# Layer-norm statistics: sums over eight chunks on GpSimd, two matmuls with ones per tile

**Trace summary.** One profiled execution on the slowest core, in us unless ns is written; L12 is line 12 of the kernel. 1 busy time (PEld: TensorE's weight loads), 2 busy tenths in 40 slices (PEclk: granted clock), 3 DMA queues, 4 the chain that ended last, 5 costly groups with the idle time before them and its releaser, 6 DMA issues.

```text
span 5376.9 us, 97255 instructions; the slowest of 8 cores (5335.6 to 5376.9 us)
## 1 busy us (share of the span) xinstructions
PE 5188.7 (96%) x40899; PEld 4046.4 (75%) x41024; DVE 2434.5 (45%) x2977; ACT 1077.0 (20%) x1321; POOL 1152.3 (21%) x392
## 2 busy tenths in 40 slices
PE   6799998989999999999999999999999999999988
PEld 2488885434444448768888888888888888888877
DVE  4344443244544541126556512465565125655653
ACT  2222221033333321001221121112211211122121
POOL 0000000011111110116336300263362002533620
PEclk9899999999999999999999999999999999999999
DMA  8941102268888864344444444544444345444433
GB/s 173 128 76 48 40 25 79 94 208 293 267 289 265 283 235 154 126 133 150 150 152 154 165 143 161 176 150 150 153 153 165 143 163 174 149 151 153 152 134 126
DMA packets 187231, 845.21 MB, mean 157 GB/s; under 512 B 15024, under 2 KB 74416, under 8 KB 108208
## 3 DMA queue, kind: packets, MB, share of 16 engines
q1 hardware_dynamic: 156656, 704.76, 38.9%
q0 software_dynamic: 30144, 134.23, 10.2%
HBM read 729.88 MB, written 159.38 MB: 165 GB/s over the span
## 4 chain that ended last, share of the span: by engine, by line
PE 93%; DMA 3%; ACT 2%; DVE 1%; issue 1%; another core or an unknown queue 1%; SPq 0%; DVEq 0%; ACTq 0%
PE ps L1520 57%; PE ps L1478 16%; PE ps L1388 9%; PE ps L1454 4%; PE ps L1499 2%; PE ps L1402 2%; PE ps L1366 2%; ACT REG L1340 1%; DMA RAW<-wqo 1%; DMA XT<-x_ds 1%; DVE REG L1085 1%; PE ps L1375 1%; PE ps L1378 1%; DMA y<-STG 1%
## 5 line engine op out<-in xcount | busy, mean ns | idle before, releaser
L1520 PE MATMUL ps<-HL,SLAB 128*128 128x256 bf16 x29184 | 3197.3, 273 | 50.2 <-DVE HL L1052 31.2
L1520 PEld LDWEIGHTS ps<-HL,SLAB 128*128 128x128 bf16 x29184 | 2859.7, 98 | 387.8 <-issue 51.9
L1085 DVE TENSOR_TENSOR REG<-REG,ps 128x1024 f32<-128x1024 f32 x720 | 839.7, 1214 | 695.7 <-PE ps L1520 694.3
L821 POOL TENSOR_TENSOR TMP<-REG 128x2048 f32<-128x2048 f32 x126 | 570.2, 4526 | 2131.8 <-DVE HL L1052 1382.4
L1478 PE MATMUL ps<-ACTH,CHUNK 128*128 128x512 bf16 x2007 | 521.9, 380 | 16.9 <-ACT CHUNK L1282 14.8
L1321 ACT CAST HL<-TMP 128x2048 bf16<-128x2048 f32 x126 | 239.1, 1898 | 1486.2 <-PE ps L1520 1152.5
L1478 PE MATMUL ps<-ACTL,CHUNK 128*128 128x512 bf16 x2007 | 521.1, 380 | 2.2
L1052 DVE TENSOR_TENSOR HL<-TMP,HL 128x2048 bf16<-128x2048 f32 x126 | 362.4, 2876 | 222.2 <-ACT HL L1321 222.2
L821 POOL TENSOR_TENSOR TMP<-TMP,REG 128x2048 f32<-128x2048 f32 x90 | 446.8, 4965 | 13.5 <-POOL TMP L821 0.9
L1478 PEld LDWEIGHTS ps<-ACTH,CHUNK 128*128 128x128 bf16 x2048 | 200.7, 98 | 257.5 <-issue 16.9
L1478 PEld LDWEIGHTS ps<-ACTL,CHUNK 128*128 128x128 bf16 x2048 | 200.7, 98 | 242.7 <-issue 1.9
(11 more groups left out here) (124 smaller groups left out, 2833.1 us busy)
## 6 DMA issues: line engine op xcount, KB each, us to landing
SLAB<-hmix SPq DMA_DIRECT2D x312, 1024.0 KB, 5.0
hmix<-MADE POOLq DMA_DIRECT2D x64, 1280.0 KB, 11.9
HRAW<-h1c SPq DMA_DIRECT2D x64, 1024.0 KB, 9.5
HRAW<-h2c SPq DMA_DIRECT2D x64, 1024.0 KB, 9.5
SLAB<-w3b SPq DMA_DIRECT2D x56, 1024.0 KB, 4.8
SLAB<-w1b SPq DMA_DIRECT2D x55, 1024.0 KB, 5.0
SLAB<-w2b SPq DMA_DIRECT2D x55, 1024.0 KB, 4.9
hmix<-CHUNK POOLq DMA_DIRECT2D x96, 256.0 KB, 12.1
```

The lines of the kernel that those rows point to most:

```text
L821: gpsimd.tensor_tensor(TMP[m % 2][:], a, REG[st.src][:, b], ALU.add if sg > 0 else ALU.subtract,).then_inc(g_sum, 1)
L1085: vector.tensor_tensor(blk, blk, pair(g, h), ALU.add if sg > 0 else ALU.subtract,).then_inc(v_out, 1)
L1520: mm = tensor.matmul(dst, SLAB[buf][:, o, kc, :], HL[st.use % 3][:, k, kc], start=(k == 0 and kc == 0), stop=(k == 1 and kc == KC - 1))
```

**Starting point.**

| | before |
|---|---|
| median time | 5372.5 us |
| time of the profiled execution | 5378.63 us |
| its span (slowest core; cores 5335.6 to 5376.9) | 5376.9 us |
| TensorE busy | 5188.7 us (96%) |
| VectorE, ScalarE, GpSimd busy | 45%, 20%, 21% |
| share of TensorE in the chain that ended last | 93% |
| 120 to 180 us: TensorE busy, granted clock, DMA busy share | 16.54 us of 60, 0.62, 0.98 |
| 340 to 740 us, each 80 us: TensorE busy, granted clock, DMA busy share | 80.00 of 80, 1.00, 0.10 to 0.14 |

**Computes.**

```python
def _layernorm(x, axis=-1, eps=1e-5):
    m = jnp.mean(x, axis=axis, keepdims=True)
    v = jnp.var(x, axis=axis, keepdims=True)
    return (x - m) / jnp.sqrt(v + eps)

xn = _layernorm(x, axis=-1)
x = x + _L0_attn_ref(xn, Wq, Wk, Wv) + _L0_ffn_ref(xn, w1_w, w1_s, ..., w3_w, w3_s)
# attention: q, k, v = xn @ W.T; mem = cumsum(fft(k) * fft(v)); ifft(mem * conj(fft(q))).real
# feed-forward: silu(w1) * w2, two hidden 4096 x 4096 layers with gelu, then w3
```

**Modification.** GpSimd adds the eight chunks of XT into SX and those of XF in place, by halves, in three adds each; TensorE then multiplies ones with one chunk of sums for each of the two. GpSimd's program now issues three of its twelve copies, then the sums of a tile, and so on; after the twelfth copy and tile 3 come the sums of tiles 4 to 7. Each sum waits for its tile's load and, in XF, for ScalarE's square.

```diff
+    SX = at("SX", 200 * K1, [128, 4, TA], F32)
 ...
         def _(gpsimd):
+            def cast_copy(name, k):
+                _, src, dst, nch, _ = next(job for job in cast_jobs if job[0] == name)
+                c0 = k * cast_step[name]
+                c1 = min(nch, c0 + cast_step[name])
+                if k > 0:
+                    gpsimd.wait_ge(d_cast[name], 16 * k)
+                gpsimd.dma_start(out=dst[c0:c1], in_=src[c0:c1]).then_inc(d_cast[name], 16)
+
+            def ln_sums(t):
+
+                gpsimd.wait_ge(d_x[t % 3], 16 * (t // 3 + 1))
+                if t > 0:
+                    gpsimd.wait_ge(p_st, t)
+                gpsimd.tensor_tensor(SX[:], XT[t % 3][:, 0:4], XT[t % 3][:, 4:8], ALU.add).then_inc(g_sx, 1)
+                gpsimd.wait_ge(g_sx, 3 * t + 1)
+                gpsimd.tensor_tensor(SX[:, 0:2], SX[:, 0:2], SX[:, 2:4], ALU.add).then_inc(g_sx, 1)
+                gpsimd.wait_ge(g_sx, 3 * t + 2)
+                gpsimd.tensor_tensor(SX[:, 0], SX[:, 0], SX[:, 1], ALU.add).then_inc(g_sx, 1)
+                gpsimd.wait_ge(a_sq, t + 1)
+                gpsimd.tensor_tensor(XF[:, 0:4], XF[:, 0:4], XF[:, 4:8], ALU.add).then_inc(g_sq, 1)
+                gpsimd.wait_ge(g_sq, 3 * t + 1)
+                gpsimd.tensor_tensor(XF[:, 0:2], XF[:, 0:2], XF[:, 2:4], ALU.add).then_inc(g_sq, 1)
+                gpsimd.wait_ge(g_sq, 3 * t + 2)
+                gpsimd.tensor_tensor(XF[:, 0], XF[:, 0], XF[:, 1], ALU.add).then_inc(g_sq, 1)
+
             for c in range(4):
                 gpsimd.wait_ge(d_raw[c], 32)
-            for name, src, dst, nch, inner in cast_jobs:
-                for k, c0 in enumerate(range(0, nch, cast_step[name])):
-                    c1 = min(nch, c0 + cast_step[name])
-                    if k > 0:
-                        gpsimd.wait_ge(d_cast[name], 16 * k)
-                    gpsimd.dma_start(out=dst[c0:c1], in_=src[c0:c1]).then_inc(d_cast[name], 16)
+            copies = [(name, k) for name, *_ in cast_jobs for k in range(cast_n[name])]
+            for i, (name, k) in enumerate(copies):
+                cast_copy(name, k)
+                if i % 3 == 2:
+                    ln_sums(i // 3)
+            for t in range(len(copies) // 3, NT_A):
+                ln_sums(t)
 ...
             def ln_stats(t):
                 b = halves(take_bank("st", t))
-                tensor.wait_ge(d_x[t % 3], 16 * (t // 3 + 1))
-                for c in range(KC):
-                    tensor.matmul(b[:, 0], ones_n[:], XT[t % 3][:, c], start=(c == 0), stop=(c == KC - 1))
-                tensor.wait_ge(a_sq, t + 1)
-                for c in range(KC):
-                    mm = tensor.matmul(b[:, 1], ones_n[:], XF[:, c], start=(c == 0), stop=(c == KC - 1))
-                mm.then_inc(p_st, 1)
+                tensor.wait_ge(g_sx, 3 * (t + 1))
+                tensor.matmul(b[:, 0], ones_n[:], SX[:, 0], start=True, stop=True)
+                tensor.wait_ge(g_sq, 3 * (t + 1))
+                tensor.matmul(b[:, 1], ones_n[:], XF[:, 0], start=True, stop=True).then_inc(p_st, 1)
```

More of the change, by code:

```diff
@@ L272, in build_nc @@
         a_sq = sem("a_sq")
+        g_sx = sem("g_sx")
+        g_sq = sem("g_sq")
         p_st = sem("p_st")
```

**After the run.** The median of all seven executions went from 5376.8 to 5342.5 us.

What follows compares the result with a forecast made beforehand. The prediction took TensorE to bound the kernel where the statistics stand and DMA to bound the prologue. Its terms, 26 + 3 + 20 = 49 us, took 5372 to about 5324 us, range 5290 to 5356.

Steps and rivals of the forecast that it cites:

- Step 1: Whole kernel: TensorE bounds it where the statistics stand, busy without a gap from 340 to 740 us; DMA bounds the prologue.
- step 4: Prologue: GpSimd stops after three copies from about 118 us, so wq comes 15 to 30 us sooner, call it 20.
- Step 2: Tile statistics: projections go on near 744.5 instead of 748.2, 3.7 us saved a tile, 26 us in seven tiles.
- Step 3: Statistics of tile 0: perhaps 3 us more saved.
- Step 5: Tiles 1 to 3: a copy ahead of the sums, plus adds slowed by VectorE, gives about 5410 us; chance 0.02 (over 2% slower).

**Why the prediction came out as it did.**

**The outcome and its causes.** The time fell by about 35 us, from 5372.5 to 5337.8, where 49 had been forecast (5324 us, 5290 to 5356). Most of the gain does not come from the matmuls taken away, but from the order of GpSimd's copies: the fourth and fifth, which set out at about 120 us before, no longer run beside the load of wq, the third of the weights that the prologue folds. With all sixteen matmuls left in and only the copies held back, each group of three until a tile's statistics were done, the kernel took 5342.7 and 5343.7 us, about 27 us less than the kernel before beside it. The rest comes from the statistics: 11.3 us in seven tiles (the stretch from the first to the last projection went from 624.8 to 613.5 us) and 3.0 in tile 0. That adds up to 41, above the 35 of the medians but inside the measured 27 to 48. That the total came within 14 us of the forecast is partly luck: the seven tiles gave 15 us less than forecast, and the order of the copies, by these figures, 7 more.

**Step 1: TensorE bounds the tiles, DMA the prologue.** Right. On the profiled core TensorE was busy without a gap from 340 to 740 us, at a granted clock of 1.00; from 120 to 180 us it was busy for 16.5 us of 60 while the DMA share was 0.98. What this left out is that three cores also waited for DMA early in the tiles (step 4).

**Step 2: 3.7 us saved per tile, 26 in seven tiles.** This is the term that was mis-sized: it measured 1.64 us in the last tile and 11.3 in all seven. The wait for GpSimd was foreseen nearly to size: the projections went on 3.61 us after the statistics began, where 3.2 had been expected. What was missing is what the wait does to the clock. TensorE stands idle for 2.5 us between its two matmuls, and the next sixteen projections run at about half speed (1.80 and 1.92 us for eight instead of 1.04), which costs 1.7 us. Such slow groups follow the gap in tiles 2 to 7 on every core, and in tile 1 on three of eight. With the first matmul simply done seven times, so that TensorE had no gap, the groups behind took 1.04 us, the tiles 602.5 us, 11.0 less, and the kernel 5314.5 to 5319.0 us, with more matmuls than in the change.

**Step 3: 3 us in tile 0.** Right. From the end of TensorE's wait for the third weight to its first projection it took 58.2 to 58.5 us before, on the six cores where TensorE did not also wait longer for the inverse transform's table, and 55.2 after, on all eight. Here the groups behind TensorE's gap took 1.02 to 1.03 us, which is full speed.

**Step 4: 20 us from the order of the copies.** The mechanism was right; the time gained, about 27 us, was more than forecast. GpSimd, once it has issued three copies, waits for tile 0's squares, and in that time the DMA serves wq: VectorE's wait for it fell from 33.7 to 19.1 us on the mean of the cores, which is 14.6 and just short of the 15 to 30 expected, and from 53.5 to 24.5 on core 6, where it was longest in both. The slowest core sets the time, so the longest wait counts more than the mean. With no copy issued until tile 0's square, the wait was 0 and the first projection came at 169.6 us instead of 202.7; with two copies put back ahead of tile 0's sums in the changed kernel, the wait went up to 27.2. Two further loads were beside the copies and had been left out. Tile 1's x came 9.2, 8.3 and 1.9 us late on three cores before, which were the three slowest; in no kernel whose copies were held, all sixteen matmuls kept, did a core's tiles take over 625.8 us, where these three had taken 637.2, 635.6 and 629.7. And the inverse transform's table comes 10 us late if the copies set out 2.5 us behind its load, as they did when they waited for the square alone (5355.6 us); in the change the adds themselves hold them for 6.6 us, and the table is in time.

The Trainium skill, "DMA: Bandwidth & Descriptors", section "Issuing engines are not separate DMA queues", says that transfers run on the same 16 DMA engines and interleave, whichever engine issued them. The traces agree: GpSimd's copies and the load of wq stand in different queues, and the wait for wq went with the copies: 33.7 us on the mean in the kernel before, 27.2 with two copies put back early, 17.5 with the copies held after the third, 0 with none.

**Step 5: the way to a slower kernel.** It did not come. No copy stood ahead of the sums of squares of tiles 1 to 3 for long enough: on the profiled core GpSimd was there first and waited for ScalarE's square in all eight tiles, 394.8 us in all. Its three adds took 2.38, 1.46 and 0.73 us, 4.6 in all, where 4.0 had been scaled from an add of 2048 elements.

**What to carry to other kernels.**

When work is put on an engine's queue between transfers that it issues, ask first what the transfers will now collide with or leave alone: here the place of twelve copies was worth about 27 us, and the fourteen matmuls taken from each tile about 14 us in all. And when TensorE is given less work but has to wait for the rest, price the wait and then the clock behind it. Where the gap is short, work that leaves the result as it is can be cheaper than the gap.

**What the hardware showed that was not expected.**

A gap of 2.5 us in TensorE, otherwise busy, can be enough for its granted clock to fall: behind the last tile's gap it was 0.59 over 4 us, between the two levels of 2.4 and 1.2 GHz, and without the gap it was 1.00. It does not always fall. On the eight cores all 48 gaps of tiles 2 to 7 (2.5 to 3.2 us) were followed by groups at about half speed (1.91 us instead of 1.04), but only three of the eight of tile 1 (2.5 us) and none of tile 0's (1.8 to 2.7 us). What tells these apart, no run here shows.

Beside GpSimd's adds some of VectorE's instructions take longer, though not on the path here: with TensorE's gap filled the tiles lost the slow groups while the scan stayed as slow (2.77 us). Beside the first add of the squares, in the last tile, a scan of 0.72 us took 2.78, and beside the second a copy of two elements took 0.98 us instead of 0.17. The timeline of the kernel before, then of the kernel after:

```profile
739.57 0.72 DVE L914 TENSOR_TENSOR_SCAN SS<-CD,carry 128x256 f32<-128x256 f32 x1
740.40 0.17 DVE L918 COPY carry<-SS 128x2 f32<-128x2 f32 x1
```

```profile
691.24 2.78 DVE L944 TENSOR_TENSOR_SCAN SS<-CD,carry 128x256 f32<-128x256 f32 x1
694.12 0.98 DVE L948 COPY carry<-SS 128x2 f32<-128x2 f32 x1
```

The Trainium skill, "GPSIMD Engine Reference", section "Key points", says that GpSimd shares its interfaces to SBUF, the on-chip memory, with VectorE and contends with VectorE's instructions that have two inputs in SBUF or run in a two-port mode. The scan, with two inputs there, agrees: it took 0.72 us without the add and 2.78 beside it. In which mode the copy ran, no run here shows.

The clock can also differ by die in one stage: with all copies held back, cores 0 to 3 ran from 840 to 900 us at 0.81 and cores 4 to 7 at 1.00, with the same program. Nor is it always a whole die: in the changed kernel with two copies early, cores 0 and 1 had 0.74 and 0.75 in that stretch, and core 2, which began its tiles 8 to 11 us sooner, had 1.00; from 900 to 960 us it was 0.81, 0.81 and 1.00. What decides it stayed open.
